# A conditional linear layer with residual products: column sums and W^T products moved ahead in a group, last sample in halves

### Which function is being tuned?

```python
# x (32, 32, 512) f32; mask (32, 512, 512) int32; W (512, 512); weights (16, 32, 32)
def layer0(x, W, b, coeff, mask):
    output = jnp.einsum('bsi,oi->bso', x, W) + b
    sign = (2 * mask - 1).astype(x.dtype)
    diff = jnp.einsum('bsi,bio->bso', x, sign)
    return output + diff * coeff[:, None, None]

x = x + layer0(x, W, b, coeff, mask)
x = x + jnp.einsum('bct,bcd->bdt', x, weights[condition])
```

### Which lines change?

The column sum opens each group, behind the wait for the group's `w2_now`. The linear products of the last two samples of a group stand ahead of the sign product of the third sample. The second product of a group's last sample is done in two halves of 256 columns, in every group; ScalarE copies the last sample of all in two halves, and the second half is announced on the semaphore `staged`, which in the groups before counts the staging of the next group. The wrap of negative conditions on VectorE takes two instructions where it took three, and `kq` is scaled on GpSimd.

```diff
--- before.py
+++ after.py
@@ -79,11 +79,12 @@
         x_now = sb("x_now", [P, 2, T, P])
         w2_now = sb("w2_now", [P, 2, BG * C])
         ident = sb("ident", [P, P])
+        lane = sb("lane", [P, 1])
         kq = sb("kq", [P, 1])
         ones = sb("ones", [C, P])
         row = sb("row", [1, 2 * B])
         cond_row = sb("cond_row", [1, B], I32)
-        wrap = sb("wrap", [1, 2 * B])
+        wrap = sb("wrap", [1, B])
         bias_row = sb("bias_row", [1, D])
         bias_all = sb("bias_all", [P, D])
         factors = sb("factors", [P, 2, B])
@@ -105,6 +106,7 @@
         cw_zero = sem("cw_zero")
         cw_landed = sem("cw_landed")
         cw_ready = sem("cw_ready")
+        lane_ready = sem("lane_ready")
         ident_zero = sem("ident_zero")
         ones_w_zero = sem("ones_w_zero")
         ones_w_ready = sem("ones_w_ready")
@@ -122,6 +124,7 @@
         xtr_done = sem("xtr_done")
         xT_act = sem("xT_act")
 
+
         staged = sem("staged")
         signs = sem("signs")
         acc_done = sem("acc_done")
@@ -163,8 +166,11 @@
 
         @block.gpsimd
         def _(pool):
-            nc.gpsimd.iota(kq[:, :], [[0, 1]], base=0, channel_multiplier=1,
-                           allow_small_or_imprecise_dtypes=True)
+
+            nc.gpsimd.iota(lane[:, :], [[0, 1]], base=0, channel_multiplier=1,
+                           allow_small_or_imprecise_dtypes=True).then_inc(lane_ready, 1)
+            pool.wait_ge(lane_ready, 1)
+            nc.gpsimd.tensor_scalar(kq[:, :], lane[:, :], 1.0 / GAP, None, ALU.mult)
             nc.gpsimd.memset(ones[:, :], 1.0)
             nc.gpsimd.memset(ident[:, :], 0.0).then_inc(ident_zero, 1)
             pool.wait_ge(ident_zero, 1)
@@ -229,24 +235,24 @@
             nc.scalar.activation(sgn[:, SLOTS - 1, 2 * D:3 * D], raw[:, SLOTS - 1, 2 * D:3 * D], ACT.Identity,
                                  bias=minus_c[:, B - 1:B], scale=twice_c[:, B - 1:B]).then_inc(x1_ready, 1)
             evacuate(B - 2).then_inc(x1_ready, 1)
-            evacuate(B - 1).then_inc(x1_ready, 1)
+            act.wait_ge(acc_done, B)
+            for lo, done, count in [(0, x1_ready, 1), (D // 2, staged, BG // 2)]:
+                nc.scalar.activation(x1[:, SLOTS - 1, lo:lo + D // 2], acc[:, BG - 1, lo:lo + D // 2], ACT.Copy)\
+                    .then_inc(done, count)
 
         @block.vector
         def _(dve):
 
             dve.wait_ge(small_landed, 48)
-            nc.vector.tensor_scalar(wrap[:, 0:B], cond_row[:, :], 0.0, float(NCOND), ALU.is_lt, ALU.mult)\
+            nc.vector.tensor_scalar(wrap[:, :], cond_row[:, :], 0.0, float(NCOND), ALU.is_lt, ALU.mult)\
                 .then_inc(table_step, 1)
             dve.wait_ge(table_step, 1)
-            nc.vector.tensor_tensor(wrap[:, B:2 * B], cond_row[:, :], wrap[:, 0:B], ALU.add)\
-                .then_inc(table_step, 1)
-            dve.wait_ge(table_step, 2)
-            nc.vector.tensor_scalar(row[:, 0:B], wrap[:, B:2 * B], 0.0, float(NCOND - 1), ALU.max, ALU.min)\
-                .then_inc(row_ready, 1)
+            nc.vector.scalar_tensor_tensor(row[:, 0:B], cond_row[:, :], float(-NCOND), wrap[:, :],
+                                           ALU.max, ALU.add).then_inc(row_ready, 1)
 
             dve.wait_ge(bc_done, 1)
             nc.vector.tensor_scalar(onehot[:, :, :], gat[:, 1, 0:B].unsqueeze(1).to_broadcast([P, T, B]),
-                                    float(GAP), kq[:, 0:1], ALU.mult, ALU.is_equal).then_inc(onehot_ready, 1)
+                                    float(NCOND - 1), kq[:, 0:1], ALU.min, ALU.is_equal).then_inc(onehot_ready, 1)
             nc.vector.tensor_tensor(coeffs[:, :, :], gat[:, 1, B:2 * B].unsqueeze(1).to_broadcast([P, 2, B]),
                                     factors[:, :, :], ALU.mult).then_inc(coeff_ready, 1)
 
@@ -342,9 +348,9 @@
                                             sgn[:, BG * g + j, D * t:D * t + D], start=False, stop=True)
                 last.then_inc(acc_done, 1)
 
-            def second(g, j):
-                return nc.tensor.matmul(mix[S * j:S * j + S, g, :], w2_now[:, g, C * j:C * j + C],
-                                        x1[:, BG * g + j, :], start=True, stop=True)
+            def second(g, j, lo, hi):
+                return nc.tensor.matmul(mix[S * j:S * j + S, g, lo:hi], w2_now[:, g, C * j:C * j + C],
+                                        x1[:, BG * g + j, lo:hi], start=True, stop=True)
 
 
             pe.wait_ge(xT_act, 4)
@@ -352,25 +358,30 @@
             with nc.Fori(0, B, SLOTS, engines=bass.OrderedEngineSet([pe.engine]), hint_back_edge=True) as turn:
                 for g in range(2):
                     first = BG * g
-
-                    pe.wait_ge(staged, turn + (first + BG // 2))
-                    for j in range(BG - 1):
+                    pe.wait_ge(staged, turn + (first + BG))
+                    nc.tensor.matmul(gat[:, g, 0:1], w2_now[0:C, g, :], ones[0:C, 0:1], start=True, stop=True)
+
+                    for j in range(2):
                         linear(g, j)
                         pe.wait_ge(signs, turn + (first + j + 1))
                         signed(g, j)
-                    linear(g, BG - 1)
-                    pe.wait_ge(staged, turn + (first + BG))
-                    nc.tensor.matmul(gat[:, g, 0:1], w2_now[0:C, g, :], ones[0:C, 0:1], start=True, stop=True)
+                    for j in range(2, BG):
+                        linear(g, j)
+                    pe.wait_ge(signs, turn + (first + BG - 1))
+                    signed(g, BG - 2)
 
                     pe.wait_ge(x1_ready, turn + (first + 2))
                     pe.wait_ge(signs, turn + (first + BG))
                     signed(g, BG - 1)
                     pe.wait_ge(x1_ready, turn + (first + BG - 1))
                     for j in range(BG - 1):
-                        last = second(g, j)
+                        last = second(g, j, 0, D)
                     last.then_inc(mix_done, 1)
                     pe.wait_ge(x1_ready, turn + (first + BG))
-                    second(g, BG - 1).then_inc(mix_done, 1)
+                    second(g, BG - 1, 0, D // 2)
+
+                    pe.wait_ge(staged, turn + (first + BG + BG // 2))
+                    second(g, BG - 1, D // 2, D).then_inc(mix_done, 1)
 
 
 _INS = ["x", "condB_coeff", "itok_B_0_15", "mask_Bx4096x4096_ik1", "L0_cond_W", "L0_cond_b", "L1_cond_weights"]
```

### What does the profiler show before the change?

How to read it: one execution, slowest core, us unless ns; L and a number is a source line. 1 busy time by engine, 2 the same in 40 slices (tenths; PEclk the granted TensorE clock), 3 DMA queues, 4 the chain that set the end, 5 groups by cost and what they waited for, 6 DMA issues and landing times.

```text
span 98.2 us, 1559 instructions
## 1 busy us (share of the span) xinstructions
PE 86.8 (88%) x648; PEld 35.7 (36%) x648; DVE 55.1 (56%) x50; ACT 25.7 (26%) x39; POOL 24.5 (25%) x30
## 2 busy tenths in 40 slices
PE   0069979999999999999999999999989988998940
PEld 0068873033243424443353244243134413431200
DVE  0020976597019924981795396566557555757160
ACT  0014368013222330332132222312410331125400
POOL 6960120009108301900470074006001600000000
PEclk9999999999999999999999999999999999999999
DMA  2999999999999999999999999999999999999961
GB/s 27 400 425 427 404 424 424 420 417 424 424 417 420 420 427 424 427 420 414 427 424 424 414 417 427 427 427 420 417 420 427 420 410 424 424 413 385 408 239 53
DMA packets 6535, 38.88 MB, mean 396 GB/s; under 512 B 757, under 2 KB 757, under 8 KB 2182
## 3 DMA queue, kind: packets, MB, share of 16 engines
q1 hardware_dynamic: 6496, 38.80, 96.2%
q10 hardware_dynamic: 38, 0.07, 0.2%
HBM read 36.77 MB, written 2.10 MB: 396 GB/s over the span
## 4 chain that ended last, share of the span: by engine, by line
PE 68%; DMA 18%; DVE 5%; POOL 5%; issue 1%; POOLq 0%
PE acc L341 23%; PE acc L336 21%; DMA raw<-in_mask_Bx4096x_ik_dram 18%; PE mix L346 10%; PE acc L296 4%; PE mix L328 4%; DVE wT L255 2%; PE acc L305 2%; POOL y L178 2%; PE gat L363 2%; POOL y L176 2%; DVE sgn L262 1%; PE gat L324 1%; DVE y L266 1%; PE gat L301 1%
## 5 line engine op out<-in xcount | busy, mean ns | idle before, releaser
L262 DVE TENSOR_SCALAR sgn<-raw,coeffs 128x2048 f32<-128x2048 int32 (+2 forms) x33 | 43.8, 1346 | 14.7 <-DMA raw<-in_mask_Bx4096x_ik_dram 14.7
L336 PE MATMUL acc<-wT,x_now 128*32 128x512 f32 x256 | 43.8, 594 | 0.0
L341 PE MATMUL acc<-sgn,x_now 128*32 128x512 f32 x256 | 40.5, 598 | 1.2 <-DVE sgn L262 1.2
L223 ACT ACTIVATE x<-acc 128x512 f32<-128x512 f32 x32 | 19.1, 597 | 55.7 <-PE acc L341 55.7
L195 POOL COPY x_now<-xT 128x512 f32<-128x512 f32 x8 | 10.8, 1347 | 39.0 <-DVE y L266 37.9
L336 PEld LDWEIGHTS acc<-wT,x_now 128*32 128x32 f32 x256 | 12.5, 109 | 16.2 <-issue 15.2
L266 DVE SCALAR_TENSOR_TENSOR y<-bias_all,gat,mix 128x512 f32<-128x512 f32 (+2 forms) x9 | 6.8, 754 | 15.8 <-PE mix L346 15.7
L346 PE MATMUL mix<-x,w_now 128*32 128x512 f32 x64 | 15.6, 595 | 0.0
L341 PEld LDWEIGHTS acc<-sgn,x_now 128*32 128x32 f32 x256 | 9.3, 108 | 14.9 <-DVE sgn L262 7.4
L198 POOL COPY w_now<-w 128x128 f32<-128x128 f32 x8 | 8.2, 1024 | 7.8 <-DVE w L275 7.8
L296 PE MATMUL acc<-ident,x 128*128 128x128 f32 x16 | 3.7, 424 | 5.7 <-POOL y L178 5.7
(11 more groups left out here) (31 smaller groups left out, 20.8 us busy)
## 6 DMA issues: line engine op xcount, KB each, us to landing
raw<-in_mask_Bx4096x_ik_dram SPq DMA_DIRECT2D x31, 1024.0 KB, 15.0
sgn<-in_x_dram SPq DMA_DIRECT2D x2, 1024.0 KB, 7.9
out_dram<-y SPq DMA_DIRECT2D x7, 256.0 KB, 15.9
x<-in_L_cond_W_dram SPq DMA_DIRECT2D x1, 1024.0 KB, 4.8
raw<-in_mask_Bx4096x_ik_dram SPq DMA_DIRECT2D x1, 512.0 KB, 16.1
raw<-in_mask_Bx4096x_ik_dram SPq DMA_DIRECT2D x2, 256.0 KB, 16.5
out_dram<-y SPq DMA_DIRECT2D x1, 192.0 KB, 2.1
x<-in_L_cond_weights_dram ACTq DMA_DIRECT2D x1, 64.0 KB, 5.3
```

Of the source, the lines that this page charges most:

```text
L223: return nc.scalar.activation(x1[:, b % SLOTS, :], acc[:, b % BG, :], ACT.Copy)
L262: return nc.vector.tensor_scalar(sgn[:, b % SLOTS, lo:hi], raw[:, b % SLOTS, lo:hi], twice_c[:, b:b + 1], minus_c[:, b:b + 1], ALU.mult, A ...
L336: nc.tensor.matmul(acc[S * t:S * t + S, j, :], x_now[:, g, t, S * j:S * j + S], wT[:, t, :], start=True, stop=False)
L341: last = nc.tensor.matmul(acc[S * t:S * t + S, j, :], x_now[:, g, t, S * j:S * j + S], sgn[:, BG * g + j, D * t:D * t + D], start=False, s ...
```

### How long did it take before?

| what | value |
|---|---|
| device time, median of 3 | 100.4 us |
| the profiled execution's own time | 101.06 us |
| its span | 98.2 us |
| TensorE matmuls, VectorE, ScalarE, GpSimd busy | 86.8, 55.1, 25.7, 24.5 us |
| DMA, mean over the span | 396 GB/s, 38.88 MB |
| chain that ended last: PE, DMA, DVE, POOL | 68%, 18%, 5%, 5% |
| VectorE idle before the mask conversions, for masks | 14.7 us |

### What happened to the run time?

Change in run time: +2.9%.

| | before | after |
|---|---|---|
| device time, median | 100.78 us (4 runs, 100.32 to 101.2) | 103.72 us (4 runs, 103.12 to 104.34) |
| ratio, 95% interval | | 1.0293 [1.0193, 1.0393] |
| the profiled execution's own time | 101.06 us | 103.12 us |
| its span | 98.2 us | 101.1 us |
| mean granted TensorE clock | 1.000 | 0.983 |

The changed kernel is slower by 2.9%. Three lines of its page tell most of it: the granted clock and the transfers over the span, and who is on the chain.

What follows compares the result with a forecast made beforehand. TensorE was taken as the early limit, then the mask transfer, then a serial tail. Late start +0.2, group overhead +0.25 and halves -0.3 gave about +0.15: 100.6 us, range 99.9 to 101.4.

Steps and rivals of the forecast that it cites:

- The loop can start only at about 23.1: Before the first group: TensorE waits for GpSimd's copy of w_now (called W^T), so its loop starts some 3.4 us later.
- Transfers should not starve: Mask transfers during the loop: eight mask slots leave room, so they keep running; no time was put on it.
- 3.4 us of lost start: Start of the loop: first linear product at 19.69 us before, only at about 23.1 after.
- Three such pairs and one more group: TensorE's loop: three pairs of groups at 17.89 us and one of about 8.7 put the last group's start at about 85.5.
- Up to 0.5 more if the split product adds time in each group: Second product's halves in each group: possible extra of up to 0.5 us; the sum took +0.25 for group overhead.
- Minus 0.3: Tail after the last sign product: halves let half a copy and part of the product overlap, 0.3 us less.
- the finish of 0.77 stays: End of the tail: the last finish of 0.77 us is not shortened by the halves.
- Two instructions fewer on VectorE's table work are off the path: VectorE's table work: two instructions fewer, expected to change nothing in the time.
- The last sign product right behind the last conversion: Last group: a gain of 0.5 us, with the conversion ending at 91.21, is not reached; it becomes plus 0.2.

### Why was the prediction wrong?

The prediction was 100.6 us, no real change, with 101.4 as its upper bound; the measured median is 103.72 against 100.78. The main cause of the slowdown is the column sum of the conditional weights at the head of a group. It makes TensorE wait before the loop for GpSimd's copy of the first group's weights, so that the loop starts 3.9 us late, and behind that pause came a half-rate clock that cost another 1.7 us. With the column sum moved alone the kernel before took 103.04 us against 100.42; with the column sum alone put back the changed kernel took 99.49.

The account, by the start of the last sample's sign products in the profiles: the first linear product is 23.61 - 19.69 = 3.92 us late, 0.27 of it by the longer setup; the low clock adds 1.70; the column sum stood between these two marks before and is ahead of both now, minus 0.31; slack absorbs 1.96, as the kernel before with extra products ahead of its loop, and nothing else changed, showed. The sum is 3.35, and 95.08 - 91.69 = 3.39 was measured. The same sum without the low clock gives 23.65 - 19.69 - 0.31 - 1.96 = 1.69 for the changed kernel with the pause filled by four extra products; measured were 1.73 (93.42 - 91.69).

- *"The loop can start only at about 23.1."* Right to 0.2 us: GpSimd's copy ended at 23.24, and the column sum started at 23.30. Its operand is the staged conditional weights, not W^T as the prediction says.
- *"Transfers should not starve."* Right: some 420 GB/s to the last masks, and no mask transfer on the chain.
- *Nothing was said of TensorE's clock.* This is the step that failed most: the sum had 3.4 us of lost start and nothing for what the pause does to the clock. TensorE paused for 3.27 us, the granted clock fell to 0.50 (1.2 GHz) at 24.0, and the first group took 10.78 us in place of 9.08. With the pause filled by extra products, down to 0.61 us in the profile, the first group took 9.08 again and the kernel 101.59 us. The Trainium skill, "TensorE: Matmul & The Clock Gate", section "Why this matters for your kernels", advises against idle gaps between bursts of matmuls, since the clock falls back to half rate; the trace agrees for the pauses of 3.27 us here and of 3.51 us with the column sum moved alone. The same page's section "Terms" prices a low clock as its length times the share of pulses that are lost; 3.4 us at half rate would be 1.7 by that, as an estimate, and the first group lost 1.70. For a low stretch under the gather this price would be too high, as the gather kept its pace (last section).
- *"Three such pairs and one more group", 62.4 us for seven groups.* This term was too small by 1.2 us. 17.89 us lay between the linear products of the first and the third group, but the first one starts with nothing of an earlier group in the way. By the column sums, groups are 9.07 us apart before and 9.08 after, 63.5 us for seven. So even without the low clock the sum of 100.6 would have been about 1 us short: the changed kernel with the pause filled by three or four extra products took 101.43 and 101.59 us, just above the upper bound of 101.4.
- *"Up to 0.5 more if the split product adds time in each group."* It adds nothing that can be seen: 9.08 against 9.07.
- *"Minus 0.3" for the halves.* By size about right, by its reason not. Whole second products in place of halves, with the column sum put back in both, gave spans of 98.1 to 98.2 us against 97.4 to 97.7, so the halves are worth some 0.5; but only 0.11 of it shows on the engines. The prediction said that the finish of 0.77 stays, but left out that VectorE runs two of them in a row: the one for the first three samples ends just when the last sample's could start. Most of the rest is a last store that lands in 2.3 us in place of 2.7, and why it does is open.
- *"Two instructions fewer on VectorE's table work are off the path."* It is one fewer (three became two), and the other half of that edit was left out: the scaling of `kq` on GpSimd is on the path. TensorE's first products start at 5.98 us in place of 5.71, and with the column sum put back the loop still starts 0.29 us later than before the change.
- *"The last sign product right behind the last conversion" is not reached.* Right for the changed kernel; with the column sum back the gain appears: the column sum stands at 90.01 in place of 91.31, the engines' last finish ends 0.35 us earlier, the span is 0.6 us shorter, and the time is 1.0% under the kernel before.

What stays open is when the clock falls. With the pause of 3.3 or 3.5 us all eight executions had spans of 100.8 us or more; with it filled by extra products seven of eight had 99.4 to 99.8, but one had 101.3. And in the three profiles with extra products a low stretch of 3.4 us began between 18.0 and 18.5 us, while TensorE worked. What starts that one was not found.

### What carries over to other kernels?

Before moving a small operation to the head of a loop, look at what its operand waits for in the first turn: there the setup chain is still running, and in a kernel whose TensorE catches up only in the last groups, a late start beyond the slack comes out at the end one for one. Count a pause of TensorE twice, once as lost time and once as a possible stretch at half clock behind it. An instruction added to the first engine of a setup chain, however short, is part of the start time. Take the period of a loop from the same instruction in successive turns, not from the first turn's start, and before splitting a tail in halves check whether the next engine is free to take the early half.

### What did the runs show of the hardware?

A granted clock of 0.50 did not slow all of TensorE's work. In the loop, four loads and matmuls of a 128x32 by 128x512 f32 product took 0.86 us at 0.50 and 0.43 at 1.00. The extra products of 128x128 by 128x256, two matmuls each, doubled too: with four of them in the changed kernel the matmuls started 0.43 us apart at 0.50 (20.26, 20.69, 21.11, 21.54), and with four of them in the kernel before the last two started 0.22 apart at 1.00 (21.76, 21.98). But the gather, four matmuls of 128x128 by 128x512, lasted 3.69 us with the clock at 0.50 from 18.3 us on, and 3.68 at full clock in the kernel before. What holds it at that pace was not tested; it reads its moving operand with a stride, and the extra products do not.

So a low stretch costs nothing under the gather, and in the changed kernel with the pause filled it cost nothing under the extra products either, as TensorE had to wait for GpSimd's copy behind them. The mean clock of the profiled execution, 0.983, is the same there as in the changed kernel, which lost 1.70 us by it. Four executions of the kernel before, on another chip, had mean clocks of 0.974 to 0.976 and spans of 98.2 to 98.4 us, no longer than the three at 0.998 to 1.000 (98.2 to 98.9). The mean clock of a run does not tell what it costs; its place does.

The low stretches also vary between executions: two of the four runs of the changed kernel had a mean clock of 0.983 (103.12 and 103.2 us, spans of 101.1 and 100.8) and two 0.95 (104.25 and 104.34, spans of 101.9 and 102.0).
